# Four-layer graph network on one core: wider ring of row buffers in the source sums, node rounds written out

**Profile.** How to read it: one execution, slowest core, us unless ns; L and a number is a source line. 1 busy time by engine, 2 the same in 40 slices (tenths; PEclk the granted TensorE clock), 3 DMA queues, 4 the chain that set the end, 5 groups by cost and what they waited for, 6 DMA issues and landing times. The chain is left out here.

```text
span 6642.7 us, 150929 instructions
## 1 busy us (share of the span) xinstructions
PE 5047.8 (76%) x39221; PEld 4303.0 (65%) x39221; DVE 4856.8 (73%) x18003; ACT 2142.9 (32%) x5377; POOL 3571.5 (54%) x3508
## 2 busy tenths in 40 slices
PE   4999899545555557777777529669999999999664
PEld 3777777334444444666666415469999999999553
DVE  6888888465555543777777558769999999999665
ACT  1000000200000001000000019658888888888100
POOL 3777777167777750777777200036666666666100
PEclk8999999766666666999999865589999999999898
DMA  2333333122222220222222123234444444444353
GB/s 76 86 88 88 84 88 88 23 50 63 62 62 63 63 42 14 66 66 66 66 66 66 26 72 92 68 100 129 127 129 128 128 129 128 128 129 128 109 154 96
DMA packets 405008, 571.25 MB, mean 86 GB/s; under 512 B 110481, under 2 KB 246218, under 8 KB 404830
## 3 DMA queue, kind: packets, MB, share of 16 engines
q1 hardware_dynamic: 244766, 287.21, 15.9%
q0 software_dynamic: 143872, 255.90, 15.0%
q10 hardware_dynamic: 16320, 27.59, 1.2%
HBM read 497.49 MB, written 72.78 MB: 86 GB/s over the span
## 5 line engine op out<-in xcount | busy, mean ns | idle before, releaser
L574 POOL DMA_INDIRECT e_rows<-table_dram,e_idx x1632 | 1595.2, 977 | 552.3 <-issue 514.9
L2014 POOL DMA_INDIRECT message_rows_dram<-x_row,x_pidx x816 | 845.8, 1037 | 691.0 <-ACT x_row L2108 491.0
L787 POOL DMA_INDIRECT e_rows<-table_dram,e_idx x816 | 823.0, 1009 | 248.4 <-issue 239.0
L2071 PE MATMUL bank<-x_w,x_hid 128*128 128x128 f32 x6528 | 832.0, 276 | 5.8 <-ACT x_hid L2116 5.8
L830 PE MATMUL bank<-e_rows,e_hot 128*128 128x160 f32 x1632 | 440.5, 440 | 512.7 <-DMA e_rows<-table_dram,e_idx 254.2
L2071 PEld LDWEIGHTS bank<-x_w,x_hid 128*128 128x128 f32 x6528 | 811.5, 192 | 24.9 <-ACT x_hid L2116 6.3
L644 PE MATMUL bank<-e_hot,e_prod_v 128*96 128x96 f32 x4896 | 788.4, 271 | 0.0
L594 ACT ACTIVATE e_hid<-bank 128x256 f32<-128x256 f32 x408 | 156.4, 383 | 1940.9 <-PE bank L617 1936.0
L639 PE MATMUL bank<-e_hot,e_prod_s 128*128 128x128 f32 x3264 | 717.0, 302 | 69.8 <-DVE l_acc_x L707 44.4
L830 PEld LDWEIGHTS bank<-e_rows,e_hot 128*128 128x128 f32 x1632 | 370.5, 289 | 550.4 <-issue 272.6
L686 DVE TENSOR_TENSOR e_prod_s<-bank,e_rows 128x128 f32<-128x128 f32 x1632 | 460.2, 282 | 358.3 <-DMA e_rows<-table_dram,e_idx 357.4
(11 more groups left out here) (397 smaller groups left out, 9823.6 us busy)
## 6 DMA issues: line engine op xcount, KB each, us to landing
x_ea<-in_attr64T SPq DMA_DIRECT2D x408, 128.0 KB
x_scaled<-attn_rows_dram SPq DMA_DIRECT2D x408, 128.0 KB
e_rows<-table_dram,e_idx POOLq DMA_INDIRECT x2448, 2.6
a_row<-message_rows_dram ACTq DMA_DIRECT2D x204, 132.0 KB, 3.0
a_row<-message_rows_dram SPq DMA_DIRECT2D x204, 132.0 KB, 2.6
e_attr<-in_attr64T SPq DMA_DIRECT2D x408, 64.0 KB
g_wide<-low_rows_dram SPq DMA_DIRECT2D x204, 128.0 KB, 2.9
x_attn_wide<-attn_rows_dram SPq DMA_DIRECT2D x408, 64.0 KB
```

What stands on the lines that cost most here:

```text
L574: nc.gpsimd.indirect_dma_start(rows[:, k.h4, j, :], None, t.table, bass.IndirectOffsetOnAxis(ap=idx[:, k.h4, j:j + 1], axis=0)).then_inc(r ...
L787: nc.gpsimd.indirect_dma_start(rows[:, k.h4, j, :], None, t.table, bass.IndirectOffsetOnAxis(ap=idx[:, k.h4, j:j + 1], axis=0)).then_inc(r ...
L2014: nc.gpsimd.indirect_dma_start(a.rows, bass.IndirectOffsetOnAxis(ap=pidx[:, k.h2, j:j + 1], axis=0), row[:, k.h2, j, :], None).then_inc(se ...
L2071: nc.tensor.matmul(o[:, s * O:(s + 1) * O], hid[:, s, c, e], w2[:, s, c, :], start=(j % 2 == 0 and s == 0 and c == 0), stop=False, skip_gr ...
```

**Old kernel.**

| what | value |
|---|---|
| time, median of 3 | 6641.29 us (6635.3 to 6641.85) |
| profiled execution: its own time, its span | 6644.46 us, 6642.7 us |
| busy share of the span: PE, DVE, ACT, POOL | 76%, 73%, 32%, 54% |
| source sums, window 6207 to 6570 us: PE busy, DVE busy, granted clock, DMA share | 238.21 us, 227.08 us, 0.98, 0.49 |
| end of layer 0, window 1205 to 1269.5 us: PE busy, DVE busy, granted clock | 55.45 us, 17.76 us, 0.95 |
| end of layer 1, window 2460 to 2589 us: PE busy, DVE busy, granted clock | 115.97 us, 12.23 us, 0.69 |
| end of layer 2, window 3743 to 3791 us: PE busy, DVE busy, granted clock | 32.34 us, 18.31 us, 0.88 |

**Reference program.**

```python
# layer 0 (layer 2 is alike, with a rotation by cos and sin in place of the gates)
o_s = agg_s @ lin2_ws * a * _inv(S_MID)
o_v = jnp.einsum('nci,cd->ndi', agg_v, lin2_wv) * a[:, :, None] * _inv(V_MID)
pre_s = sc_s + o_s
pre_v = sc_v + o_v
scalars = jax.nn.silu(pre_s[:, :64])
gates = jax.nn.sigmoid(pre_s[:, 64:96])
...
# layer 1
m_agg = jax.ops.segment_sum(m, dst, num_segments=n)
hs = m_agg[:, :MUL0] @ Ws * LIN_S
hv = jnp.einsum('nui,uw->nwi', m_agg[:, MUL0:].reshape(n, MUL1, 3), Wv) * LIN_V
return x + jax.nn.relu(h)
...
# layer 3: messages summed at their source node (row), for each of two directions
h = jnp.where(mask[:, None], h, 0.0)
return jax.ops.segment_sum(h, row, num_segments=n)
...
flow_total = jnp.concatenate([flow_t2d, flow_d2t], axis=1)
```

**Change tried.** In the source sums the ring has six row buffers, with six of `rel` and `hot`. One DMA of 128 partitions, issued by SyncE, loads a group where there were two of 64. `rel` is made by ScalarE (`activation`, Identity, scale −1, the base as bias) and no longer by VectorE; VectorE counts a semaphore there that nobody waits on. The loop body holds twelve groups instead of four. The base tile `a.baseB` is used as before, now added.

In the ends of layers 0, 1 and 2 the copy buffers are doubled, the copies are signalled for each half round, and TensorE's order becomes: first half of the next round's mix, second step of this round, second half of the next round's mix. TensorE's and ScalarE's rounds (and VectorE's in layer 1) are written out with constant addresses instead of a loop. In layer 1 the scalar sums and their copies get 96 rows instead of 64, the last 32 being zero, so that all operands of the stage have the same number of rows.

```diff
+UF, FI, RF = 12, NG // 12, 6
+
+class FlowGroup:
+    def __init__(self, eng, i, c, base=0):
+        static = isinstance(i, int) and isinstance(base, int)
+        hold = (lambda v: v) if static else eng.snap
+        self.at = i * UF + c
+        self.n = hold((base + i) * UF + c)
+        self.h2, self.h6 = c % 2, c % RF
+        self.turn = (base + i) * (UF // RF) + c // RF
+        self.done, self.prev, self.back2, self.back4, self.back6 = (
+            self.n + k for k in (RF + 1, RF, RF - 1, RF - 3, RF - 5))
...
+def run_flow(eng, step, ahead, behind, base):
...
+    count = (NG - ahead - behind) // UF
+    for k in range(-ahead, behind):
+        step(of(0, k, False))
+    with eng.Fori(0, count) as i:
+        for u in range(UF):
+            step(of(i, behind + u, True))
...
@@ finish_gated
-        sT = sb("sT", [96, NB * P])
-        vT = sb("vT", [96, NB * P])
+        sT = sb("sT", [96, 2, NB * P])
+        vT = sb("vT", [96, 2, NB * P])
...
+                mix(0, 0)
+                mix(0, 1)
+                for i in range(NI):
+                    if i + 1 < NI:
+                        mix(i + 1, 0)
+                    turn(i)
+                    if i + 1 < NI:
+                        mix(i + 1, 1)
...
-                    act.wait_ge(S["mixed"], i + 1)
-                    act.wait_ge(S["turned"], i + 1)
                     for q in range(2):
-                        nc.scalar.copy(sT[0:srows, q * half:(q + 1) * half], s_ps[q][0:srows, 0:half])
-                        last = nc.scalar.copy(vT[:, q * half:(q + 1) * half], v_ps[q][0:96, 0:half])
-                    last.then_inc(S["mixed_copied"], 1)
+                        act.wait_ge(S["mixed"], i * 2 + q + 1)
+                        if i > 1 and q == 0:
+                            act.wait_ge(S["turned"], i - 1)
+                        nc.scalar.copy(sT[0:srows, i % 2, q * half:(q + 1) * half], s_ps[q][0:srows, 0:half])
+                        nc.scalar.copy(vT[:, i % 2, q * half:(q + 1) * half],
+                                       v_ps[q][0:96, 0:half]).then_inc(S["mixed_copied"], 1)
...
@@ finish_product
-                    terms.append((weights[0:64, 0, :], acc.S[:, 0, c]))
+                terms.append((weights[0:96, 0, :], acc.S[:, 0, c]))
...
-                    terms = [(weights[0:64, 1 + k, :], acc.S[:, 1 + k, c]) for k in range(3)]
+                terms = [(weights[0:96, 1 + k, :], acc.S[:, 1 + k, c]) for k in range(3)]
...
-                    nc.tensor.matmul(out[u][:, 0:64], sT[:, u * P:(u + 1) * P], weights[0:64, 11, 0:64],
+                    nc.tensor.matmul(out[u][:, 0:64], sT[:, i % 2, u * P:(u + 1) * P], weights[0:96, 11, 0:64],
...
+            nc.vector.memset(sT[64:96], 0.0).then_inc(S["spare_rows"], 1)
...
@@ flow_sums
-            row = core.sb("a3_row", [P, 4, TG, ROW], F32, ectx)
-            rel = core.sb("a3_rel", [P, 4, TG], F32, ectx)
-            hot = core.sb("a3_hot", [P, 4, TG, 2 * AWIN], F32, ectx)
+            row = core.sb("a3_row", [P, RF, TG, ROW], F32, ectx)
+            rel = core.sb("a3_rel", [P, RF, TG], F32, ectx)
+            hot = core.sb("a3_hot", [P, RF, TG, 2 * AWIN], F32, ectx)
...
-                    sp.wait_ge(S["sums"], k.back4)
-                    sp.dma_start(row[0:64, k.h4, :, :].rearrange("p j c -> p (j c)"),
-                                 rows[k.span(1), 0:64].rearrange("a p f -> (a p) f")).then_inc(in_[k.h4], 16)
+                    sp.wait_ge(S["sums"], k.back6)
+                    sp.dma_start(row[0:P, k.h6, :, :].rearrange("p j c -> p (j c)"),
+                                 rows[k.span(1), 0:P].rearrange("a p f -> (a p) f")).then_inc(in_[k.h6], 16)
...
-                    act.wait_ge(S["sums"], k.back4)
-                    act.dma_start(row[64:P, k.h4, :, :].rearrange("p j c -> p (j c)"),
-                                  rows[k.span(1), 64:P].rearrange("a p f -> (a p) f")).then_inc(in_[k.h4], 16)
+                    act.wait_ge(in_[k.h6], k.landed(1))
+
+                    act.wait_ge(S["hot"], k.back6)
+                    nc.scalar.activation(rel[:, k.h6, :], row[:, k.h6, :, H], ACT.Identity,
+                                         bias=a.baseB[:, k.span(1)], scale=-1.0).then_inc(S["rel"], 1)
...
-                def relative(k):
-                    dve.wait_ge(in_[k.h4], k.landed(2))
-
-                    dve.wait_ge(S["hot"], k.back4)
-                    nc.vector.tensor_scalar(rel[:, k.h4, :], row[:, k.h4, :, H], a.baseB[:, k.span(1)], -1.0,
-                                            ALU.subtract, ALU.mult).then_inc(S["rel"], 1)
...
                     if at(2):
-                        relative(at(2))
+                        dve.sem_inc(S["steps"], 1)
                     if at(-1):
                         add_sums(at(-1), begin)
...
-                    run(dve, step, ahead=2, behind=1, base=dve.snap(p * IT))
+                    run_flow(dve, step, 2, 1, dve.snap(p * FI))
...
-                acc.S, acc.V = sb("acc_s", [64, 4, NP]), sb("acc_v", [96, 4, NP])
+                acc.S, acc.V = sb("acc_s", [96, 4, NP]), sb("acc_v", [96, 4, NP])
```

More of the change, by code:

```diff
@@ L135, in span, with landed, of, at @@
         return ds(self.at * size + offset, width)
+UF, FI, RF = 12, NG // 12, 6
[9 more added lines that the diff above has]
+            self.n + k for k in (RF + 1, RF, RF - 1, RF - 3, RF - 5))
+        self.fixed = isinstance(i, int)
+    def landed(self, k):
+        return self.turn * (16 * k) + 16 * k
+    def span(self, size):
+        if self.fixed:
+            return slice(self.at * size, self.at * size + size)
+        return ds(self.at * size, size)
+def run_flow(eng, step, ahead, behind, base):
+    def of(i, k, whole):
+        groups = {}
+        def at(d):
+            if d not in groups:
+                groups[d] = FlowGroup(eng, i, k + d, base) if whole or 0 <= k + d < NG else None
+            return groups[d]
+        return at
+    count = (NG - ahead - behind) // UF
[4 more added lines that the diff above has]
+            step(of(i, behind + u, True))
+    for k in range(behind + UF * count, NG + behind):
+        step(of(0, k, False))
 def run(eng, step, ahead=0, behind=0, base=0):
@@ L886, in add_sums @@
                 add(acc.V[:, :, w], o[0:96, 0:4 * WIN].rearrange("p (k w) -> p k w", k=4))
-                add(acc.S[:, :, w], o[0:64, 4 * WIN:8 * WIN].rearrange("p (k w) -> p k w", k=4)).then_inc(
+                add(acc.S[0:64, :, w], o[0:64, 4 * WIN:8 * WIN].rearrange("p (k w) -> p k w", k=4)).then_inc(
                     S["added"], 1)
@@ L950, in _, with mix @@
             def _(pe):
[L951 to L966, removed]
+                def mix(i, q):
+                    c = slice(i * NB * P + q * half, i * NB * P + q * half + half)
+                    if i:
+                        pe.wait_ge(S["mixed_copied"], (i - 1) * 2 + q + 1)
+                    nc.tensor.matmul(s_ps[q][0:srows, 0:half], weights[:, 0, 0:srows], acc.A[:, 0, c], start=True,
+                                     stop=False)
+                    nc.tensor.matmul(s_ps[q][0:srows, 0:half], weights[0:96, 1, 0:srows], acc.C[:, c],
+                                     start=False, stop=True)
+                    terms = [(weights[:, 2 + k, :], acc.A[:, k, c]) for k in range(3)]
+                    terms.append((weights[0:96, 5, :], acc.B[:, c]))
+                    if not rot:
+                        terms += [(weights[0:96, 6 + k, :], acc.X[:, k, c]) for k in range(3)]
+                    for m, (a, b) in enumerate(terms):
+                        last = nc.tensor.matmul(v_ps[q][0:96, 0:half], a, b, start=m == 0,
+                                                stop=m == len(terms) - 1)
@@ L975, in _, with copies @@
                     last.then_inc(S["turned"], 1)
+                mix(0, 0)
[6 more added lines that the diff above has]
+                        mix(i + 1, 1)
             @block.scalar
             def _(act):
-                act.sem_inc(S["mixed_copied"], 1)
-                with act.Fori(0, NI) as i:
-                    act.wait_ge(S["mixed"], i + 1)
-                    act.wait_ge(S["turned"], i + 1)
+                def copies(i):
@@ L987, in _ @@
+                        nc.scalar.copy(vT[:, i % 2, q * half:(q + 1) * half],
+                                       v_ps[q][0:96, 0:half]).then_inc(S["mixed_copied"], 1)
+                for i in range(NI):
+                    copies(i)
                     if not rot:
@@ L1075, in finish_product @@
     nc = core.nc
-    S = {n: core.sem(f"{name}_{n}") for n in ("mixed", "mixed_copied", "out", "tmp", "used")}
+    S = {n: core.sem(f"{name}_{n}") for n in ("mixed", "mixed_copied", "out", "tmp", "used", "spare_rows")}
     with ExitStack() as ctx:
         sb = lambda n, s, d=F32: core.sb(f"{name}_{n}", s, d, ctx)
-        sT = sb("sT", [64, NB * P])
-        vT = sb("vT", [96, NB * P])
+        sT = sb("sT", [96, 2, NB * P])
+        vT = sb("vT", [96, 2, NB * P])
```

(96 more changed lines are left out.)

17 lines of the change are left out of this document (9 added, 8 removed).

**Effect.** Change in run time: -2.9%.

| | before | after |
|---|---|---|
| time, median | 6638.6 us (6635.3 to 6641.85, 4 runs) | 6447.88 us (6437.87 to 6459.84, 4 runs) |
| ratio, 95% interval | | 0.9713 [0.9694, 0.9733], faster |
| profiled execution: its own time, its span | 6644.46 us, 6642.7 us | 6442.03 us, 6440.3 us |

A forecast was written before the change was run, and what follows sets the result against it. VectorE's step, held by late rows, was taken to bound the source sums. Gains of 75 (sums), 22 (end of layer 1) and 13 us (ends of layers 0 and 2), plus a small clock share, gave 6641 - 116 = 6525 us, range 6465 to 6580.

The forecast's parts named there:

- What bounds the source sums: Source sums: VectorE's step holds the stage, late row loads hold VectorE; six buffers should take the lateness away.
- The floor of VectorE's step: Source sums: shortest step 1.48 us, 0.1 us less for `rel`, about 1.38 us a group, 75 us off.
- The floor that was set aside: Source sums: a floor at TensorE's 1.15 us a group would give 122 us.
- The turn of the loop: Source sums: given no term; VectorE's 0.57 us idle before `rel` was mostly put down to the row DMA.
- The end of layer 1: Five rounds: 1.48 us copy waits and about 0.4 us at each row change go, 22 us in all.
- the clock: End of layer 1: granted clock 0.69; steadier TensorE could raise it for 30 us more, or leave it.
- One queue for whole groups: Source sums: 264 KB loads pacing 2.0 us a group cost 51 us, total about 6657 us; slower given 0.02.
- The ends of layers 0 and 2: They lose the wait for copies, 1.5 us a round over 10 rounds: 13 us.

**Why the prediction was right in direction and too small.**

**The main cause.** The kernel is 191 us faster, and three things make most of it: in the source sums, rows that arrived too late for a ring of four buffers and `rel` (each row's node number relative to the window) in VectorE's step (84.8 us together: the stage takes 333.3 us with four buffers and `rel` on VectorE, 285.3 us with six buffers, and 248.5 us with `rel` on ScalarE too); the turns of a short loop (29.1 us: 362.4 us before, 333.3 us with twelve groups an iteration and one load a group); and in the end of layer 1 TensorE's clock (130.0 to 76.0 us, mean granted clock 0.68 to 0.97; by an estimate below the clock makes about 38 of these 54 us).

**What bounds the source sums: right.** The prediction said that VectorE's step holds the stage and that late row loads hold VectorE. With only the ring put back to four buffers the stage took 319.5 us instead of 248.5 us, and the idle before each step was the row DMA's again. The cost of lateness depends on the rest: six buffers bring 71.0 us with `rel` on ScalarE and 48.0 us with `rel` on VectorE, which fits a shorter step needing its rows earlier.

**The floor of VectorE's step: the step that failed first.** The prediction took a step of 1.48 us with 0.32 us idle, the shortest of its rows, for VectorE's own, took 0.1 us off for `rel`, and got 1.38 us a group; the stage measured 1.22 us. That step stood right behind a turn of the loop. With six buffers and `rel` on VectorE a plain step, away from the turn, takes 1.29 us, and the step right behind a turn 1.57 us, with no row late. Of the 1.48 us part thus belonged to the turn, and the releaser does not decide it: the same step names the row DMA at one turn of the kernel before and VectorE's own instruction at another. And `rel` is worth 0.15 us in a plain step (1.29 to 1.14 us) and 36.8 us in the stage, not 0.1 us a group or 20 us.

**The floor that was set aside.** The prediction gave 122 us as the gain if TensorE's 1.15 us a group were the floor, and did not use it. In the changed kernel TensorE is recorded busy for ten groups on end at 1.13 us each, and plain steps are 1.14 us. 204 groups of 1.14 us and 17 turns of 0.78 us make 246 us of the stage's 248.5 us. So the stage now runs close to TensorE's own work; no run tried whether VectorE would allow less.

**The turn of the loop: a term left out.** The idle before `rel` was 0.75 us at every fourth group, and the loop held four groups. The prediction read all idle time before `rel` as late rows and priced the longer loop at nothing. With six groups an iteration instead of twelve the stage was 13.2 us longer, 0.78 us for each of 17 more turns. From four to twelve groups 34 turns fall away, 26.5 us. The profile puts this same idle of 0.75 us down to the row DMA in the kernel before, to TensorE in the changed kernel, and to VectorE's own instruction with `rel` back on VectorE. The period, and not the releaser, gave it away. What takes the time in a turn was not taken apart.

Together: a gain forecast at 75 us for the sums measured 113.9 us; the loop (with the one load a group, 29.1 us) had no term in the sum, and ring and `rel` gave 84.8 us for the 75 us.

**The end of layer 1: the sizes of both terms.** The forecast was 22 us, from pauses for the copies and idle at changes between 96 and 64 rows, and named the clock (0.69 in its window) as an uncertain 30 us more, of which the sum kept only 6 us. It measured 54.0 us. By the means of the two windows, the stage stood at the low level (1.2 GHz) for about 64% of 130 us before and 6% of 76 us after. In the kernel before, half a mix (the 22 matmuls that multiply the sums by the output weights) took 12.22 us at the lower level (2480.98 to 2493.20 us); in the kernel with 64 rows put back the same half took 6.26 us at the upper (2481.38 to 2487.64 us). By this ratio of 1.95 the clock accounts for about 40 - 2 = 38 us, an estimate from these rows; the other 16 us are pauses and changes of rows. With 96 rows, half a mix took 5.92 us (2453.11 to 2459.03 us) and a second step 2.20 us (2459.03 to 2461.23 us), against 6.26 us and 3.68 us (2477.70 to 2481.38 us) with 64 and 96 rows in turn, all at the upper level: over five rounds about 11 us for the changes of rows, some 0.15 us each. Of TensorE's pauses of 1.48 us before each of the five second steps one of 0.83 us is left, some 7 us. The forecast of 22 us for both overrated the changes of rows because it took the idle of 0.92 us in weight loads for lost time: matmuls are recorded through nearly all of it.

**Why the clock rose: largely the equal rows.** With 64 rows put back and the new order kept, the clock rose later at the start, fell at two second steps, and the stage took 105.3 us; with 96 rows and the old order it fell once and the stage took 84.2 us; with both parts of the change it was 76.0 us, and 1.00 in nearly every window after the first 5 us. By these, the rows bring 29.3 us on top of the new order, and the new order 8.2 us on top of the rows; each of these kernels was timed once. Against the kernel before, the rows would bring 45.8 us alone and the new order 24.7 us alone, but both kernels also keep the written-out rounds and the earlier copies of the change, and in the one with the old order the pauses were 0.83 us where they had been 1.48 us. So unequal rows are enough to bring the clock down; what pauses of 1.48 us would do with equal rows is not shown. What it is in the alternation that lowers the clock stays open. With 64 rows and the new order TensorE was recorded busy all the time where the clock fell, but ends of matmuls are modelled, so small gaps would not show.

The 32 zero rows that buy this cost next to nothing: a weight load of the scalar sums took 163 ns in the median with 96 rows in the changed kernel and 160 ns with 64 rows put back, and their matmul of 320 columns 433 and 429 ns. The Trainium skill, page "TensorE: Matmul & The Clock Gate", section "LDWEIGHTS (loading the stationary operand)", states that a load's time goes by its columns and not by its rows; these medians agree.

**One queue for whole groups: rightly held unlikely.** The risk named was that one load of 264 KB a group, issued by one engine, would pace the stage. It landed in 3.0 us in the median, as the later of the two loads of 132 KB did before (2.6 and 3.0 us), and the DMA share rose from 0.49 to 0.76 at 220 GB/s without holding VectorE. The Trainium skill, page "SBUF — State Buffer", section "Can I just issue two DMAs to hit both halves?", states that two transfers to the two halves of the partitions hardly beat one of them, and that one transfer over all 128 reaches all ports. The landing times here agree with that.

**The ends of layers 0 and 2: right, but for the clock.** 18.6 us for a forecast of 13 us. TensorE's pauses for the copies went, as read: ten of 1.48 us before, two of 0.84 us after, and its idle in the two stages fell from 23.0 to 9.9 us, 13.1 us. The other 5.5 us are busy time (98.4 to 92.9 us) at a higher mean clock (0.92 to 0.95 and 0.90 to 0.96), for which the forecast had no term.

**What to carry to other kernels.**

Before idle time is put down to one cause, look at its period: what comes back once an iteration is the loop's own turn, whatever releaser the profile names, and a longer body divides it. A short step right behind the turn is not the engine's floor; look for one away from it, and where the loop is too short to have one, hold the floor for unknown. Weigh the next engine's floor too: here the stage went on to TensorE's 1.13 us a group. In a stage bound by TensorE at a low granted clock, as the end of layer 1 was, operands equal in rows, even with zeros, are worth a try before the pauses are closed.

**What the runs showed of the hardware that was not expected.**

- TensorE's granted clock fell to 0.50 while it was recorded busy without a gap, when second-step matmuls alternated between operands of 96 and 64 rows; with 96 rows throughout it fell at most once in the stage (mean of the stage 0.68 before, 0.79 with 64 rows and the new order, 0.93 with 96 rows and the old order, 0.94 to 0.97 with both).
- A turn of a loop shared by four engines costs 0.78 us, and not only in its longest idle time: the two steps behind it are longer too. It seems to cost as much while the stage waits for late rows: 29.1 us came off with 34 turns less (and one load in place of two) where the rows were still late.
- `rel`, 128x4 numbers, takes 300 ns on ScalarE and 229 ns on VectorE, but on VectorE it cost only 0.15 us of a plain step: there the next instruction starts 0.21 us after its start, and without it TensorE's 1.13 us fill the step.
- After the change the source sums step at 1.14 us. VectorE (0.25 us) and TensorE's weight loads (0.16 to 0.18 us) still show idle time put down to "issue" (a wait for nothing that the profile shows), while TensorE's matmuls show none between turns. Which of them sets the pace was not tried.
